# Second edge loop of a graph network: two of 64 tiles of gathered rows brought row by row through ScalarE and SyncE

**Trace summary.** One profiled execution on the slowest core, in us unless ns is written; L12 is line 12 of the kernel. 1 busy time (PEld: TensorE's weight loads), 2 busy tenths in 40 slices (PEclk: granted clock), 3 DMA queues, 4 the chain that ended last, 5 costly groups with the idle time before them and its releaser, 6 DMA issues. The chain is left out here.

```text
span 9683.0 us, 98708 instructions
## 1 busy us (share of the span) xinstructions
PE 6106.0 (63%) x23786; PEld 4063.2 (42%) x23786; DVE 3925.0 (41%) x6979; ACT 911.4 (9%) x1485; POOL 6065.9 (63%) x6297
## 2 busy tenths in 40 slices
PE   5777777777777777777774455555455555544555
PEld 4444544445444444544453333333333333333333
DVE  4444444444444444444452333333333333333333
ACT  3111111111111111111131000000000000000001
POOL 4666666666666666666646666666666666666664
PEclk7777777777777778777886666666667666766677
DMA  5222222222332233323231111111111111111112
GB/s 153 80 80 81 79 81 80 80 81 79 81 80 80 79 81 81 81 79 81 79 98 43 47 46 46 47 46 47 47 45 47 46 46 47 46 47 47 46 47 61
DMA packets 517379, 646.42 MB, mean 67 GB/s; under 512 B 213282, under 2 KB 340458, under 8 KB 516948
## 3 DMA queue, kind: packets, MB, share of 16 engines
q0 software_dynamic: 200704, 411.44, 16.6%
q1 hardware_dynamic: 303844, 227.85, 8.5%
q10 hardware_dynamic: 12768, 6.42, 0.2%
HBM read 617.04 MB, written 28.13 MB: 67 GB/s over the span
## 5 line engine op out<-in xcount | busy, mean ns | idle before, releaser
L554 POOL DMA_INDIRECT G<-p_tab,idxs x3136 | 3069.7, 979 | 1796.7 <-issue 876.1
L1064 POOL DMA_INDIRECT hT<-h_tab,idxs x3136 | 2966.3, 946 | 1575.1 <-issue 925.8
L1105 PE MATMUL psA<-S,hT 128*128 128x256 f32 x3136 | 1013.3, 460 | 1059.5 <-issue 1050.9
L1105 PE MATMUL psA<-hT 128*128 128x256 f32 x3136 | 958.5, 436 | 1093.6 <-issue 1088.0
L665 DVE TENSOR_TENSOR_SCAN R<-mk,R,psM 128x512 f32<-128x512 bf16 x784 | 998.5, 1274 | 1329.0 <-remote 693.1
L601 PE MATMUL psE<-E,O 128*128 128x64 f32 x6272 | 1014.9, 316 | 555.9 <-DVE E L676 402.5
L589 PE MATMUL psM<-Z,w 128*128 128x512 f32 x1568 | 1050.3, 758 | 427.7 <-ACT Z L642 379.5
L1105 PEld LDWEIGHTS psA<-S,hT 128*128 128x128 f32 x3136 | 729.2, 234 | 1346.2 <-issue 1240.9
L1105 PEld LDWEIGHTS psA<-hT 128*128 128x128 f32 x3136 | 679.6, 218 | 1376.9 <-issue 1299.2
L601 PEld LDWEIGHTS psE<-E,O 128*128 128x128 f32 x6272 | 959.9, 234 | 632.4 <-DVE E L676 455.1
L585 PE MATMUL psZ<-oh,Qw 65*128 65x512 f32 x1568 | 974.3, 706 | 33.1 <-issue 21.7
(11 more groups left out here) (87 smaller groups left out, 3256.5 us busy)
## 6 DMA issues: line engine op xcount, KB each, us to landing
mk<-marks SPq DMA_DIRECT2D x392, 256.0 KB
G<-p_tab,idxs POOLq DMA_INDIRECT x3136
pl<-marks SPq DMA_DIRECT2D x392, 128.0 KB
hT<-h_tab,idxs POOLq DMA_INDIRECT x3136
Qw<-q_tab SPq DMA_DIRECT2D x784, 32.0 KB
xa<-in_x SPq DMA_DIRECT2D x28, 448.0 KB, 6.7
p_tab<-pr SPq DMA_DIRECT2D x14, 448.0 KB, 3.2
idxs<-in_src_cols SPq DMA_DIRECT2D x392, 8.0 KB
```

Source lines behind the costliest of these rows:

```text
L554: pool.indirect_dma_start(G[:, r, j, :], None, p_tab, bass.IndirectOffsetOnAxis(ap=idxs[:, s, j:j + 1], axis=0)).then_inc(gathered[r], 16)
L1064: pool.indirect_dma_start(G[:, s, j, :], None, h2_tab, bass.IndirectOffsetOnAxis(ap=idxs[:, s, j:j + 1], axis=0)).then_inc(l1_gathered[q], 16)
L1105: ins = nc.tensor.matmul(psA[:, b, u * NB * W:(u + 1) * NB * W], G[:, 2 * q + u, j, :], S[q // 2 % 2][:, q % 2, u * GT + j, :, :].rearrang ...
```

**Starting point.**

| quantity | value |
|---|---|
| time without a profile, median of 3 | 8190.63 us |
| span of the profiled execution | 9683.0 us |
| GpSimd busy | 6065.9 us, 63% |
| VectorE, TensorE, ScalarE busy | 41%, 63%, 9% |
| gathers of the first loop (line 554) | 3136, 979 ns each, idle before 1796.7 us |
| gathers of the second loop (line 1064) | 3136, 946 ns each, idle before 1575.1 us |
| 16 matmul passes of one pair (line 1105), full speed | 3.5 us (32 in 7.07 us) |
| copy of a pair's sums out of PSUM (line 1152) | 0.60 us |
| issue of one `typ` load on SyncE, early in the second loop | 0.43 us |
| landing of a small load (`biasc`) after its issue | 2.1 us |

**Computes.**

```python
W = (w_comp @ weight.reshape(B, I * O)).reshape(R, I, O)      # 4 bases, 8 relations
proj = jnp.einsum('ni,rio->nro', h, W)
msg = proj[src, rel_type]                                     # one row per edge
agg = jax.ops.segment_sum(msg, dst, num_segments=h.shape[0])
out = relu(h @ root_weight + agg + bias)
```

**Modification.** The last group of each turn had four tiles fetched by GpSimd. Now GpSimd fetches two of them, SyncE the third and ScalarE the fourth, so GpSimd issues 62 gathers a turn instead of 64. The two other engines load indices from SBUF into registers, four at a time, and issue one DMA of one row for each. SyncE does 32 rows at each of the first four steps of a turn; ScalarE does 20 at each of the first six and 8 at the seventh, before the step's copy. SyncE waits at a turn's start for the last pair of the turn before. Each fetches its 128 indices of the next turn in two parts. TensorE waits for these rows at the eighth pair. In the stage between the loops semaphores of the first load of `x` are used again.

```diff
+ACT_ROWS = (20, 20, 20, 20, 20, 20, 8, 0)
+SP_ROWS = (32, 32, 32, 32, 0, 0, 0, 0)
...
+def row_gather(eng, to, table, rows, at, n, top, landed):
+    for a in range(at, at + n, LOADS):                      # LOADS = 4
+        regs = [eng.alloc_register(f"row{next(NUMBERS)}") for _ in range(LOADS)]
+        eng.load(regs, rows[0:1, a:a + LOADS])
+        for m, r in enumerate(regs):
+            v = eng.snap(r, min_val=0, max_val=top)
+            eng.dma_start(to[a + m:a + m + 1, :], table[bass.ds(v, 1), :]).then_inc(landed, 16)
+        for r in regs:
+            eng.free_register(r)
...
@@ SyncE, step(i, q)
+                            if SP_ROWS[q]:
+                                if q == 0 and there(i - 1):
+                                    sp.wait_ge(pair_done, PPL * i)
+                                    sp.nop(nofuse=True)
+                                if q % 2 == 0:
+                                    sp.wait_ge(sp_srcs[q // 2], 16 * (i + 1))
+                                    sp.nop(nofuse=True)
+                                row_gather(sp, G[:, GPL - 1, GT - 2, :], h2_tab, sp_rows, sum(SP_ROWS[:q]), SP_ROWS[q], NP - 1,
+                                           sp_landed[q])
+                                if q % 2 == 1 and not last:
+                                    srcs(i + 1, q // 2)
                             if q % QUAD == QUAD - 1 and ...:
...                                indices(...)
                             if q % OCT == 0:               # OCT = 4
...                                loads of typ and relc for the next four pairs
@@ GpSimd
-                                for j in range(GT):
+                                for j in range(GT - 2 * (s == GPL - 1)):
                                     pool.indirect_dma_start(G[:, s, j, :], None, h2_tab,
@@ TensorE, sums(i, q)
+                            if q == PPL - 1:
+                                for n in range(4):
+                                    pe.wait_ge(sp_landed[n], 16 * SP_ROWS[n] * (i + 1))
+                                    pe.wait_ge(act_landed[n], ends_at[n] * (i + 1))
@@ ScalarE, step(i, q)
+                            if ACT_ROWS[q]:
+                                if q == 0 or q == 3:
+                                    act.wait_ge(act_srcs[q // 3], 16 * (i + 1))
+                                    act.nop(nofuse=True)
+                                row_gather(act, G[:, GPL - 1, GT - 1, :], h2_tab, act_rows, sum(ACT_ROWS[:q]), ACT_ROWS[q], NP - 1,
+                                           act_landed[q // 2])
...
                             act.wait_ge(pair_done, p + 1)
                             nc.scalar.activation(A[...], psA[...], ACT.Copy).then_inc(sums_copied, 1)
```

More of the change, by code:

```diff
@@ L3 @@
 from contextlib import ExitStack
+from itertools import count
 P = 128
@@ L21 @@
 BEHIND = 11
+LOADS = 4
+NUMBERS = count()
+ACT_ROWS = (20, 20, 20, 20, 20, 20, 8, 0)
+SP_ROWS = (32, 32, 32, 32, 0, 0, 0, 0)
 def after(eng, sem, n):
@@ L27, in after, with gnn @@
         eng.wait_ge(sem, n)
+def row_gather(eng, to, table, rows, at, n, top, landed):
[7 more added lines that the diff above has]
+            eng.free_register(r)
 def there(k):
     return not (isinstance(k, int) and k < 0)
-def gnn(nc, x, dst, first, last, src_cols, dst_cols, next_cols, type_cols, w, W1, b1, W2, b2, U1, c1, U2, c2,
+def gnn(nc, x, dst, first, last, src_cols, src_flat, dst_cols, next_cols, type_cols, w, W1, b1, W2, b2, U1, c1, U2, c2,
         basis, comp_t, root, bias, out, n_real):
@@ L811, in rows @@
                 return xa[:, k * CH:(k + 1) * CH, :]
-            x_again = [sem(f"x_again{n}") for n in range(NCH)]
             wts_loaded = sem("wts_loaded")
@@ L837, in _ @@
                     for k in range(NCH):
-                        sp.dma_start(rows(k), x_rows[:, k * CH:(k + 1) * CH, :]).then_inc(x_again[k], 16)
+                        sp.dma_start(rows(k), x_rows[:, k * CH:(k + 1) * CH, :]).then_inc(x_loaded[k], 16)
                     for k in range(NCH):
@@ L847, in _ @@
                     for k in range(NCH):
-                        pool.wait_ge(x_again[k], 16)
+                        pool.wait_ge(x_loaded[k], 32)
                         nc.gpsimd.tensor_tensor(rows(k), rows(k), c2b[:, :].unsqueeze(1).to_broadcast([P, CH, D]), ALU.add).then_inc(x_offset, 1)
@@ L960, in gnn @@
         l1_added = sem("l1_added")
+        act_landed = [sem(f"act_landed{n}") for n in range(4)]
+        sp_landed = [sem(f"sp_landed{n}") for n in range(4)]
+        act_srcs = [sem(f"act_srcs{n}") for n in range(2)]
+        sp_srcs = [sem(f"sp_srcs{n}") for n in range(2)]
         sum_sems = [l1_consts, l1_iota, consts_kept, *kinds_loaded, *l1_idx_loaded, *l1_gathered, types_hot, coef_step, hot_ready, sel_ready, pair_done,
-                    sums_copied, l1_added]
+                    sums_copied, l1_added, *act_landed, *sp_landed, *act_srcs, *sp_srcs]
         def sum_edges(tag):
@@ L996, in sum_edges, with landed_in @@
                 idxs = sb("idxs1", [P, GPL, GT], i32)
+                act_rows = sb("act_rows", [1, P], i32)
+                sp_rows = sb("sp_rows", [1, P], i32)
+                act_half = sum(ACT_ROWS[:3])
+                sp_half = sum(SP_ROWS[:2])
+                ends_at = [16 * (sum(ACT_ROWS[2 * n:2 * n + 2])) for n in range(4)]
+                assert sum(ACT_ROWS) == P and sum(SP_ROWS) == P
+                def landed_in(q):
+                    return 16 * (2 * GT - 2 * (q == PPL - 1))
                 psA = ps("psA1", [P, BANKS, 2 * NB * W])
@@ L1031, in _, with srcs @@
                             indices(q, q)
+                        def srcs(i, h):
+                            a, b = ((0, sp_half), (sp_half, P))[h]
+                            sp.dma_start(sp_rows[0:1, a:b], row(src_flat)[:, bass.ds(i * (GPL * GE) + GPL * GE - 2 * P + a, b - a)]
+                                         ).then_inc(sp_srcs[h], 16)
+                        srcs(0, 0)
+                        srcs(0, 1)
                         def step(i, q):
                             p = PPL * i + q
+                            last = isinstance(i, int) and i == L1I - 1
+                            if SP_ROWS[q]:
[9 more added lines that the diff above has]
+                                    srcs(i + 1, q // 2)
                             if q % QUAD == QUAD - 1 and not (isinstance(p, int) and p + PPL >= NPAIR):
                                 for n in range(q - QUAD + 1, q + 1):
-                                    sp.wait_ge(l1_gathered[n], 16 * 2 * GT * (i + 1))
-                                sp.nop(nofuse=True)
+                                    sp.wait_ge(l1_gathered[n], landed_in(n) * (i + 1))
+                                    sp.nop(nofuse=True)
                                 indices(p + PPL - QUAD + 1, q - QUAD + 1)
@@ L1101, in sums @@
                             pe.wait_ge(sel_ready, p + 1)
-                            pe.wait_ge(l1_gathered[q], 16 * 2 * GT * (i + 1))
+                            pe.wait_ge(l1_gathered[q], landed_in(q) * (i + 1))
+                            if q == PPL - 1:
+                                for n in range(4):
+                                    pe.wait_ge(sp_landed[n], 16 * SP_ROWS[n] * (i + 1))
+                                    pe.wait_ge(act_landed[n], ends_at[n] * (i + 1))
                             for u in range(2):
@@ L1147, in _, with srcs @@
                                 keep_root(k)
+                        def srcs(i, h):
+                            a, b = ((0, act_half), (act_half, P))[h]
+                            act.dma_start(act_rows[0:1, a:b], row(src_flat)[:, bass.ds(i * (GPL * GE) + GPL * GE - P + a, b - a)]
+                                          ).then_inc(act_srcs[h], 16)
+                        srcs(0, 0)
+                        srcs(0, 1)
                         def step(i, q):
                             p = PPL * i + q
+                            last = isinstance(i, int) and i == L1I - 1
+                            if ACT_ROWS[q]:
[4 more added lines that the diff above has]
+                                           act_landed[q // 2])
+                                if q == 2 and not last:
+                                    srcs(i + 1, 0)
+                                if q == 6 and not last:
+                                    srcs(i + 1, 1)
                             act.wait_ge(pair_done, p + 1)
@@ L1312, in _ @@
                     sp.wait_ge(out_stored, 16 * NCH)
-_INS = ['x', 'dst', 'first', 'last', 'src_cols', 'dst_cols', 'next_cols', 'type_cols', 'w', 'W1', 'b1', 'W2', 'b2', 'U1', 'c1',
+_INS = ['x', 'dst', 'first', 'last', 'src_cols', 'src_flat', 'dst_cols', 'next_cols', 'type_cols', 'w', 'W1', 'b1', 'W2', 'b2', 'U1', 'c1',
         'U2', 'c2', 'basis', 'comp_t', 'root', 'bias']
@@ L1341 @@
         'x': np.pad(x, ((0, n_pad - n), (0, 0))), 'dst': np.pad(dst_pad, (1, 0), constant_values=-1),
```

(2 more changed lines are left out.)

**Forecast.** It took the second loop, bound by GpSimd at 80 us a turn, to become bound by a serial chain of about 107.5 us; 48 turns cost about 1320 us, giving 9500 us, range 8700 to 10200.

**Effect.** New time over old: 1.2406, so slower.

| | time, us | against before |
|---|---|---|
| before | 8190.63 | |
| after | 10169.83 | 1.2406 (1.2382 to 1.2429) |

Of three executions of the changed kernel two took 10151.75 and 10169.83 us; a third was in a slow state at 17813.42 us and is left out of the ratio. The kernel lost 1979 us. Over 49 turns of the second loop that is 40.4 us a turn: about 120 us in place of 80.0 us. The profiled execution is the timed one of 10169.83 us (its span is 10168.0 us), so its times can be taken as they stand.

The account below looks back on a forecast made before the run.

Parts of the forecast that it names:

- one chain of serial steps that closes on itself: Second loop's turn: SyncE, VectorE, TensorE, ScalarE and bases in series, about 107.5 us a turn against 80.
- GpSimd sets the pace at 1.25 us a gather: Second loop before: 64 tiles take 80.0 us a turn; two gathers fewer give 77.5 us, 122 us off.
- the longer idle times in the profile of before: GpSimd's idle times in the profile, claimed to be the profile's own slowing; undisturbed, a gather starts every 1.25 us.
- A row costs 0.52 us: Register load plus one-row DMA on SyncE or ScalarE: 0.52 us a row, 67 us per tile.
- The load of four registers: Index load into registers before four rows: about 0.7 us, or 0.17 us a row when four share it.
- the forecast's 0.36 us: DMA part of a row: eight DMAs of one 512-byte row took 2.90 us, 0.36 us each.
- The types of pairs 5 to 8 come behind all of SyncE's rows: SyncE issues these types only after all its 128 rows: 67 us, 3.5 us other issues, 2 us to land.
- The two pairs on TensorE: Fifth and eighth pair of a turn, links of the chain, priced at 3.5 us each.
- The prediction's way to a faster kernel: Issue and load under 0.33 us a row: chain shorter than 77.5 us, GpSimd sets the pace, 8068 us; faster 0.13.

**Why the prediction was right, and where its sizes were off.**

The main cause of the loss is the order of work that the change made, not the price of the transfers: each turn of the loop became one chain of serial steps that closes on itself, about 120 us long, where GpSimd's 64 gathers took 80 us. The prediction named this chain; its sum was 670 us short, and the measured 10169.8 us lies inside its range of 8700 to 10200 us by only 30 us. The direction and the mechanism were foreseen; that the time still fell inside the range is owed to the range's width. Two links of the chain were shown by runs. With SyncE's loads of types and destinations put ahead of its rows, and all 256 rows kept, the time fell from 10169.8 to 8804.9 us. What was left, 12.8 us a turn, is ScalarE's own program, in which 128 rows stand between the copies: with ScalarE's rows alone the kernel took 8793.7 us, the same within 0.2%. With SyncE's rows alone, and the types behind them, it took 9516.5 us. With half the rows in the unchanged order of work the chain fell under GpSimd's pace, and the kernel took 8118.2 us, 0.7% less than before.

Point by point, as the prediction went:

- GpSimd sets the pace at 1.25 us a gather, and the longer idle times in the profile of before belong to the profiling: right. The profiled span of the kernel with half the rows, 8117.2 us, is its unprofiled time, and there 3087 gathers took 3863 us, busy and idle together, 1.25 us each. The kernel before has 49 gathers more: at that pace it should take 8179 us, and on the same chip it took 8176.6 us.
- A row costs 0.52 us: mis-sized, 0.57 measured (64 rows in 36.54 us). Its parts were off both ways. The load of four registers took 0.56 us, not 0.7. One row's DMA took 0.23 us on the queue; the forecast's 0.36 us was the step from one DMA to the next, spaces included. But four rows took 2.28 us, where the forecast makes 2.1: the load, four DMAs, four moves of 0.03 and four register operations of 0.04 us are 1.75 us of it, and 0.53 us lie between these instructions. The forecast had no term for the moves and the register operations.
- The types of pairs 5 to 8 come behind all of SyncE's rows, and the chain closes through VectorE, TensorE, ScalarE's last rows and the bases: right in its order, but not in all its sizes. The links of one turn of the changed kernel, from the end of the bases at 6994.60 us of its trace to their next end at 7116.40:

| link | forecast, us | measured, us |
|---|---|---|
| SyncE's rows and other issues, types landed | 72.5 | 81.2 |
| VectorE, coefficients and selection | 6.05 | 6.3 |
| TensorE, fifth pair, to ScalarE's copy | 3.5 | 6.7 |
| ScalarE, copies and 28 rows | 16 | 16.6 |
| landing | 2 | 1.1 |
| TensorE, eighth pair | 3.5 | 6.2 |
| bases | 3.6 | 3.6 |
| sum | 107.2, put as about 107.5 | 121.8 |

- So the predicted 9500 us was short by 670 us, 13 to 14 us a turn, in two terms. SyncE's part was 9 us too small: 128 rows at 0.05 us more make 6 of it, and its other issues, the waits between them included, took 7.3 us in place of 3.5, less 0.6 us by which the types landed sooner. The two pairs on TensorE were 6 us too small, because they were priced at 3.5 us, as in a run of matmuls at the full clock. In the chain TensorE has stood idle before each of them (39.84 and 10.87 us), and the granted clock shows what that costs, in these windows of the changed kernel (stretch, length, then busy us of TensorE, its weight loads, VectorE, ScalarE and GpSimd, TensorE's granted clock, DMA share, GB/s):

```profile
7031.70:7038.70 7.00, 7.00 (x33) 5.84 (x32) 3.54 (x6) 0.00 (x0) 1.46 (x2) 1.00 0.04 7
7082.20:7092.10 9.90, 9.90 (x32) 8.25 (x33) 7.18 (x13) 0.60 (x1) 7.51 (x8) 0.70 0.18 53
7106.60:7112.90 6.30, 6.30 (x17) 5.12 (x18) 0.00 (x0) 0.00 (x0) 4.77 (x6) 0.57 0.18 52
7112.90:7116.40 3.50, 3.50 (x9) 1.23 (x7) 0.00 (x0) 0.00 (x0) 2.59 (x4) 1.00 0.16 45
```

  Two pairs took 7.0 us at a granted clock of 1.00, that is 2.4 GHz, and 9.9 us at a mean of 0.70 after the idle time; the eighth pair alone took 6.3 us at 0.57, mostly at the lower level of 1.2 GHz. The Trainium skill, in "TensorE: Matmul & The Clock Gate", section "What's actually happening", says that the throttled clock is the default state and that activity releases it. The trace agrees: 0.57 in the pair after the wait, 1.00 in the bases right behind it.
- The prediction's way to a faster kernel was a row under 0.33 us, which would make the chain shorter than GpSimd's 77.5 us and the time 8068 us: it did not come, as a row took 0.57 us. That a chain shorter than GpSimd's turn gives the gain back was right, as the kernel with half the rows shows at 8118.2 us.

**What to carry to other kernels.**

Work moved to an idle engine is not free because its sum fits into the loop's time: write down where in that engine's program order it stands, which loads or copies stand behind it, and follow them to the point where the chain closes on itself. If that chain is longer than the pace-setter's turn, no running ahead of the pace-setter helps. Put the loads that others wait for ahead of bulk issues, and price work that now stands behind a wait at the clock that it will find.

**What the runs showed of the hardware.**

- A DMA of one row cost its queue only 0.23 us, yet a row cost 0.57 us: the register load, the register operations and the spaces between instructions were the larger part. The Trainium skill, in "DMA: Bandwidth & Descriptors", section "Latency and other measured facts", puts a floor of about 600 ns under a load into registers, which loading four at a time spreads. The trace lies under that floor, and the measurement decides: loads of four registers had medians of 555 and 585 ns, down to 470, and in the kernel with half the rows the first loop's loads of one register had a median of 426 ns, down to 268. Sharing pays all the same: four loads of one register would be an estimated 1.7 us by that median, one load of four took 0.56 us.
- The time lost in the chain was also lost by GpSimd, which the profile of the changed kernel shows waiting 2048 us for indices. From that group alone it would be read as a cause, but TensorE in the second loop waited 3179 us for VectorE's selections and 549 us for the landing of rows, and the profile puts no wait of it down to GpSimd's gathers. With ScalarE's rows alone GpSimd waited 9 us for indices and 624 us for TensorE instead. So GpSimd's wait is an effect of the chain.
- The queue that has 128 rows in its turn stood still for about 3 us before each new turn, between its branch and its next register operation. On ScalarE this took 3.4 us with the types first (6370.3 to 6373.7 us) and 3.2 us with ScalarE's rows alone (6356.1 to 6359.3). With half the rows, and so a shorter program, the same step took 0.3 us (6339.0 to 6339.3). With SyncE's rows alone it took 0.2 us on ScalarE and 2.5 us on SyncE. In the two kernels that ScalarE bounds, the types first and ScalarE's rows alone, it lies on the chain, an estimated 3 of the 12.8 and 12.6 us a turn that they lose. Instructions fetched by one queue rose from 41 packets (0.34 MB) in the kernel before to 616 packets (5.05 MB) after; they were 54 packets with half the rows and 328 and 329 with one engine's rows alone. So code loading is the likeliest reason. The Trainium skill, in "Runtime: NRT & Kernel Launch", section "Instruction fetch mechanics", says that a taken branch out of the pages at hand stops the queue for a fetch. The rows fit that, but no run here took the fetch alone away, so it is argued and not shown.
